# Query rows grouped by product of parts, six and two transfers, maxima paced by scores steps, and idle products in the prologue

## The diff under test

1. The rows are grouped by product first and by half of the heads second: 16 rows for each of the six products. SP sends 6 transfers of 128 KB for a chunk where it sent 12 of 64 KB. The maxima's rows are ordered so that a unit takes 2 transfers where it took 4.
2. in_group and placer are built for the new order: GpSimd's list before the placer has 12 dependent steps where it had 6, with a semaphore of its own (groups_ready) on which DVE's k_set now waits; DVE loses a wait and two small operations.
3. Each max job gets a due step: a unit's jobs are spread evenly, by cost, over the steps between nine steps before the first scores of the unit ahead of it and nine steps before its own. Steps are counted by scores products alone; hin groups don't count.
4. At most one vin product is added at a time, 1.7 apart by the planner's clock.
5. pv of the block before stands ahead of a block's last scores product, not behind it.
6. PE gets 24 products of the identity with itself in the prologue ("warm"): 11 ahead of cond, 2 behind it, 3 behind the transposes of chunk 0, 8 ahead of the placing. Nothing reads them.

```diff
-    KROWS = len(PRODUCTS) * HD
-    MROWS, SROWS = 2 * KROWS, 2 * KROWS + 4
-    LO_ROWS, MID_ROWS = HD, 3 * HD
+    MROWS = len(PRODUCTS) * 2 * HD
+    SROWS = MROWS + 4
+    LO_ROWS, MID_ROWS = 2 * HD, 6 * HD
...
-    MAX_LEAD, MAX_RATE = 9.0, 0.74
+    LEAD = 9
...
+    first_step = [G * first_block[u] for u in order]
+    cost = [0.07 + 0.565 * j[5] * j[7] / CH for j in jobs]
+    due = []
+    for p, u in enumerate(order):
+        mine = [j for j in range(len(jobs)) if jobs[j][0] == u]
+        spent, total = 0.0, sum(cost[j] for j in mine)
+        begin = first_step[p - 1] - LEAD if p else -99
+        for j in mine:
+            due.append(begin + spent / total * (first_step[p] - LEAD - begin))
+            spent += cost[j]
+
     def maxes():
-        while vins and vins[0][0] <= st["now"]:
+        if vins and max(vins[0][0], st["next_vin"]) <= st["now"]:
             emit(vins.pop(0)[1])
-        while st["job"] < len(jobs) and st["spent"] <= st["now"] * MAX_RATE + MAX_LEAD:
+            st["next_vin"] = st["now"] + 1.7
+        while st["job"] < len(jobs) and due[st["job"]] <= st["step"]:
             one_max()
...
-    plan += [("stats", c0), ("silu",), ("norm", c0), ("cond",), ("stats", c1), ("norm", c1)]
-    plan += [("hT", c0), ("q0", c0), ("q_rest", c0, 0), ("q1", c0), ("q_rest", c0, 1), ("k", c0), ("k_rest", c0), ("k_mid", c0), ("v", c0), ("k_set", c0)]
+    plan += [("stats", c0), ("silu",), ("norm", c0), ("warm", 11), ("cond",), ("warm", 2), ("stats", c1), ("norm", c1)]
+    plan += [("hT", c0), ("warm", 3), ("q0", c0), ("q_rest", c0, 0), ("q1", c0), ("q_rest", c0, 1)]
+    plan += [("k", c0), ("k_rest", c0), ("k_mid", c0), ("v", c0), ("k_set", c0), ("warm", 8)]
...
-        for g in GORDER:
+        for i, g in enumerate(GORDER):
+            if n and i == G - 1:
+                plan.append(("pv", n - 1))
+                if blocks[n - 1][3]:
+                    plan.append(("evac", blocks[n - 1][0]))
+                    smalls.append((st["now"] + 1.0, ("oT", blocks[n - 1][0])))
             plan.append(("scores", n, g))
+            st["step"] += 1
             step(STEP)
-        if n:
-            plan.append(("pv", n - 1))
-            if blocks[n - 1][3]:
-                plan.append(("evac", blocks[n - 1][0]))
-                smalls.append((st["now"] + 2.0, ("oT", blocks[n - 1][0])))
...
-                                for hf in range(2):
-                                    r = KROWS * hf + n * HD
-                                    sp.dma_start(qa[r:r + HD, b, :, 2 * t0:2 * t0 + 2 * CH],
-                                                 qp[i][32 * hf:32 * hf + 32, q_no[c] % 2, :, :]).then_inc(q_in[c], 16)
+                                sp.dma_start(qa[2 * HD * n:2 * HD * (n + 1), b, :, 2 * t0:2 * t0 + 2 * CH],
+                                             qp[i][:, q_no[c] % 2, :, :]).then_inc(q_in[c], 16)
...
-                    for hf in range(2):
-                        for a in range(2):
-                            r, s = MROWS + 2 * hf, 8 * (2 * hf + a)
-                            q0 = 2 * (t * P + Q * a)
-                            sp.dma_start(qa[r:r + 2, b, :, q0:q0 + 2 * Q],
-                                         shiftT[s:s + 8, place[u] % 2, :]).then_inc(shift_in[u], 16)
+                    for a in range(2):
+                        q0 = 2 * (t * P + a * Q)
+                        sp.dma_start(qa[MROWS:SROWS, b, :, q0:q0 + P],
+                                     shiftT[16 * a:16 * a + 16, place[u] % 2, :]).then_inc(shift_in[u], 16)
...
-                        own(gp.tensor_scalar(in_group[:, 2:3], rowno[:, :], float(MROWS), None, ALU.is_ge))
-                        own(gp.tensor_scalar(in_group[:, 3:4], rowno[:, :], float(MROWS + 2), None, ALU.is_lt))
-                        own(gp.tensor_tensor(in_group[:, 2:3], in_group[:, 2:3], in_group[:, 3:4], ALU.mult))
-                        own(gp.tensor_scalar(in_group[:, 3:4], rowno[:, :], float(KROWS), None, ALU.is_lt))
-                        own(gp.tensor_tensor(in_group[:, 0:1], in_group[:, 2:3], in_group[:, 3:4], ALU.add))
-                        gp.tensor_scalar(in_group[:, 1:2], in_group[:, 0:1], -1.0, 1.0, ALU.mult, ALU.add
-                                         ).then_inc(rows_ready, 1)
+                        own(gp.memset(in_group[:, 2:9], 1.0))
+                        even = in_group[:, 2:8]
+                        own(gp.affine_select(out=even, in_=even, compare_op=ALU.is_ge, fill=0.0, base=-HD,
+                                             pattern=[[-2 * HD, 6]], channel_multiplier=1))
+                        own(gp.affine_select(out=even, in_=even, compare_op=ALU.is_ge, fill=0.0, base=2 * HD - 1,
+                                             pattern=[[2 * HD, 6]], channel_multiplier=-1))
+                        own(gp.tensor_scalar(in_group[:, 8:9], rowno[:, :], float(MROWS + 2), None, ALU.is_ge))
+                        for n in range(6):
+                            own(gp.tensor_tensor(in_group[:, 8:9], in_group[:, 8:9], in_group[:, 2 + n:3 + n], ALU.add))
+                        own(gp.tensor_copy(in_group[:, 1:2], in_group[:, 8:9]))
+                        gp.tensor_scalar(in_group[:, 0:1], in_group[:, 8:9], -1.0, 1.0, ALU.mult, ALU.add
+                                         ).then_inc(groups_ready, 1)
...
+                    v.wait_ge(groups_ready, 1)
...
+                if kind == "warm":
+                    for i in range(x[1]):
+                        mm(m_bank[NM - 1][:, 0:P], ident[:, :], ident[:, :])
```

More of the change, by code:

```diff
@@ L77, in adaln_attention_moe_kernel @@
     side, smalls, vins = [], [], []
-    st = dict(now=0.0, job=0, spent=0.0, free=0.0, ffn=0, up=0, h_ready={}, down=None)
+    st = dict(now=0.0, step=0, next_vin=0.0, job=0, free=0.0, ffn=0, up=0, h_ready={}, down=None)
     def then(x):
@@ L138, in one_max @@
         st["job"] += 1
-        st["spent"] += 0.07 + 0.565 * jobs[j][5] * jobs[j][7] / CH
         plan.append(("max", j))
@@ L309, in adaln_attention_moe_kernel @@
         ka = sb("ka", [P, 2, B, T], bf16)
-        in_group = sb("in_group", [P, 4], f32)
+        in_group = sb("in_group", [P, 9], f32)
         va = sb("va", [P, NU, 32], f32)
         mn = sb("mn", [P, 2, 2, 2, 2, NPAIR], f32)
-        shift = sb("shift", [P, 2, 4, 2, NPAIR], bf16)
+        shift = sb("shift", [P, 2, 2, 2, 2, NPAIR], bf16)
         shiftT = sb("shiftT", [32, 2, P], bf16)
@@ L341, in adaln_attention_moe_kernel @@
         consts, wk_ready, rows_ready, cleared = sem("consts"), sem("wk_ready"), sem("rows_ready"), sem("cleared")
+        groups_ready = sem("groups_ready")
         placer_ready = sem("placer_ready")
@@ L493, in _ @@
                             for r in range(NPAIR):
-                                rows = placer[:, i, r, :].rearrange("p (f n d) -> p f n d", f=2, d=HD)[:, :, n, :]
+                                rows = placer[:, i, r, 2 * HD * n:2 * HD * (n + 1)].rearrange("p (f d) -> p f d", f=2)
                                 ins = gp.affine_select(out=rows, in_=rows, compare_op=ALU.not_equal, fill=1.0, base=-r,
@@ L606, in _ @@
                     act.wait_ge(small_ready[at[x]], use[x] + 1)
-                    act.wait_ge(rows_ready, 4)
+                    act.wait_ge(rows_ready, 3)
                     if k:
@@ L621, in _ @@
                     if place[u] >= 2:
-                        act.wait_ge(shift_in[order[place[u] - 2]], 64)
+                        act.wait_ge(shift_in[order[place[u] - 2]], 32)
                     act.activation(shiftT[:, place[u] % 2, :], small[at[x]][0:32, 0:P // 2].bitcast(bf16),
@@ L799, in _ @@
                         v.wait_ge(small_ready[at[before]], use[before] + 1)
-                    own(v.tensor_copy(shift[:, s, :, 0, :], whole))
-                    v.tensor_tensor(shift[:, s, :, 1, :], whole, shift[:, s, :, 0, :], ALU.subtract).then_inc(max_split, 1)
+                    own(v.tensor_copy(shift[:, s, :, :, 0, :], whole))
+                    v.tensor_tensor(shift[:, s, :, :, 1, :], whole, shift[:, s, :, :, 0, :], ALU.subtract).then_inc(max_split, 1)
                 elif kind == "oT":
@@ L878, in _ @@
                 kind = x[0]
-                if kind == "cond":
+                if kind == "warm":
+                    for i in range(x[1]):
+                        mm(m_bank[NM - 1][:, 0:P], ident[:, :], ident[:, :])
+                elif kind == "cond":
                     small_free(x)
@@ L966, in _ @@
                     pe.transpose(small[at[x]][0:32, 0:P // 2].bitcast(bf16),
-                                 shift[:, place[u] % 2, :, :, :].rearrange("p x s r -> p (x s r)"), identb[:, :]
+                                 shift[:, place[u] % 2, :, :, :, :].rearrange("p a f s r -> p (a f s r)"), identb[:, :]
                                  ).then_inc(small_ready[at[x]], 1)
@@ L974, in _ @@
                     if first and g == GORDER[0]:
-                        pe.wait_ge(shift_in[u], 64)
```

(1 more changed line is left out.)

16 lines of the change are left out of this document (6 added, 10 removed).

## Where the time went without the edit

| | us |
|---|---|
| median of 3 runs | 462.48 |
| lowest and highest | 461.78, 463.95 |
| profiled execution, whole | 462.68 |
| its span, first to last instruction | 460.9 |

### Profiler output for the unedited kernel

The page is one execution under the profiler, slowest core; times in us unless marked ns, Lnnn a source line. Parts: engine busy times, 40 slices in busy tenths (PEclk is TensorE's granted clock), DMA queues, the critical chain, the costliest instruction groups (busy, mean ns, idle before and its releaser), DMA issues.

```text
span 460.9 us, 6084 instructions
## 1 busy us (share of the span) xinstructions
PE 393.7 (85%) x2049; PEld 176.0 (38%) x2049; DVE 272.2 (59%) x639; ACT 231.0 (50%) x423; POOL 154.5 (34%) x277
## 2 busy tenths in 40 slices
PE   3997585897989995989789999899999998875996
PEld 2353232432436333333236443333543442214542
DVE  4666574475877886556447874788868711113342
ACT  1314263454667864344346553666776564762400
POOL 5905495545550249341207030023109120202000
PEclk9867599797999999798999999999999998995999
DMA  5003700021000440021620000000062000000000
GB/s 138 1 1 50 173 2 1 1 55 18 1 1 1 93 97 2 0 51 19 135 50 25 1 2 0 24 1 1 1 149 40 2 0 6 18 0 2 0 0 23
DMA packets 15934, 13.67 MB, mean 30 GB/s; under 512 B 5728, under 2 KB 11504, under 8 KB 15904
## 3 DMA queue, kind: packets, MB, share of 16 engines
q1 hardware_dynamic: 15488, 12.90, 13.0%
q10 hardware_dynamic: 416, 0.39, 0.3%
HBM read 9.65 MB, written 1.15 MB: 23 GB/s over the span
## 4 chain that ended last, share of the span: by engine, by line
PE 63%; DVE 10%; POOL 9%; SPq 5%; ACT 5%; issue 4%; DMA 3%; POOLq 0%; ACTq 0%; DVEq 0%
PE bank L869 59%; DVE mn L787 5%; POOL xn L473 3%; SPq L391 3%; SPq L409 3%; ACT pr L630 2%; DMA qa<-shiftT 2%; POOL pr L566 2%; PE bank L1039 1%; POOL rstd L464 1%; DVE sl L859 1%; DMA xs<-in_L_attn_x 1%; POOL sl L559 1%; PE bank L899 1%; DVE q_left L745 1%
## 5 line engine op out<-in xcount | busy, mean ns | idle before, releaser
L787 DVE TENSOR_REDUCE mn<-bank 128x1 f32<-128x512 f32 (+6 forms) x304 | 179.2, 628 | 77.4 <-PE bank L869 76.9
L630 ACT ACTIVATE pr<-bank 128x512 f32<-128x512 f32 x288 | 159.5, 599 | 114.1 <-PE bank L869 113.4
L869 PE MATMUL bank<-qa,ka 100*128 100x512 bf16 x288 | 112.0, 398 | 19.2 <-DMA qa<-shiftT 15.5
L869 PE MATMUL bank<-ka,qa 96*128 96x512 bf16 (+7 forms) x384 | 112.3, 335 | 10.6 <-DVE sl L859 7.3
L566 POOL TENSOR_SCALAR_AFFINE_SELECT pr<-pr 128x256 f32<-128x256 f32 x128 | 49.2, 427 | 172.7 <-ACT pr L630 172.5
L869 PE MATMUL bank<-pr,va 128*32 128x512 f32 x576 | 80.9, 635 | 4.2 <-POOL pr L566 4.0
L869 PE MATMUL bank<-hT_parts,up_parts 128*128 128x512 f32 x216 | 68.3, 443 | 0.1
L869 PEld LDWEIGHTS bank<-qa,ka 100*128 100x128 bf16 x288 | 28.4, 101 | 103.6 <-ACT pr L630 37.7
L869 PEld LDWEIGHTS bank<-ka,qa 96*128 96x128 bf16 x384 | 36.1, 103 | 45.0 <-DVE mn L787 14.4
L869 PEld LDWEIGHTS bank<-hT_parts,up_parts 128*128 128x128 f32 x216 | 40.0, 197 | 17.6 <-issue 8.8
L859 DVE TENSOR_TENSOR sl<-sl,bank 128x512 f32<-128x512 f32 x36 | 24.7, 685 | 25.9 <-PE bank L869 20.4
(11 more groups left out here) (139 smaller groups left out, 309.2 us busy)
## 6 DMA issues: line engine op xcount, KB each, us to landing
comb_wide<-comb_rows SPq DMA_DIRECT2D x6, 1024.0 KB, 10.1
qa<-qp SPq DMA_DIRECT2D x36, 64.0 KB
xs<-in_L_attn_x SPq DMA_DIRECT2D x4, 256.0 KB, 5.2
qa<-shiftT SPq DMA_DIRECT2D x64, 2.0 KB
out_x<-xs SPq DMA_DIRECT2D x4, 256.0 KB, 3.1
sl<-in_L_ffn_e_win SPq DMA_DIRECT2D x1, 512.0 KB, 3.9
sl<-in_L_ffn_e_vin SPq DMA_DIRECT2D x1, 512.0 KB, 5.6
w_out<-in_L_ffn_e_wout SPq DMA_DIRECT2D x1, 512.0 KB, 5.5
```

The costliest lines, as they stand in the source:

```text
L630: act.activation(pr[:, n % NPB, g, :], s_bank[in_s[x] % NS][:, :], ACT.Exp, scale=SCALE).then_inc(s_read, 1)
L787: v.tensor_reduce(mn[:, place[u] % 2, part, hf, a, r:r + n], m_bank[k % NM][:, 0:n * w].rearrange("p (n w) -> p n w", w=w), AX.X, ALU.max, ...
L869: return pe.matmul(out, lhsT, rhs, start=start, stop=stop, skip_group_check=True)
```

## Expected

TensorE's work plus its 67.2 us of idle time was taken to bound the kernel. Gains 6.8 + 5.9 + 10.1 + 4.0 = 26.8, less 4.0 + 1.0, made 21.8: 462.5 - 21.8 = 440.7 us, range 430 to 453.

## On the chip

Faster: a run takes 2.7% less time than it did.

| | us |
|---|---|
| the changed kernel, median of 4 runs | 449.92 (448.61 to 452.19) |
| the kernel before, median beside it | 462.44 (461.78 to 463.95) |
| ratio, 95% interval | 0.973 (0.968 to 0.978) |
| predicted | 440.7 (430 to 453), faster 0.91 |
| profiled execution, its span | 452.19, 450.5 |

The change made the kernel faster by 12.5 us, a little more than half of the 21.8 of the sum; 449.9 is near the 450.5 of rival A. The profiled execution is the slowest of its four.

The account below looks back on a forecast made before the run.

Parts of the forecast that it names:

- rival A: Stalls partly re-absorbed: DVE or GpSimd is next behind each and the clock falls elsewhere; 12 gained, 450.5 us, chance 0.24.
- 12.7 predicted: Fewer transfers on the SP queue remove stall and cold clock at unit 1 (6.8 us) and unit 9 (5.9).
- Rival C: Issues take 1.42 us, so six hold the queue like twelve; units 1 and 9 keep their 12.7; 453.5 us, chance 0.05.
- 10.1 less 4.0 of DVE's debt: Pacing gains 8.1 of stalls and 2.0 of clock; max jobs moved out of hin stretches cost 4.0 of 15.7.
- so the stalls of units 3, 11 and 6 go: 3.96 + 1.3 + 2.85 = 8.1: With maxima due nine steps earlier, TensorE's waits before these units' first scores vanish, 8.1 us gained.
- The 7.3 us for gated tiles: TensorE's four waits for a tile that DVE multiplies, 7.3 us, stay, since GpSimd's norms stay ahead of the gates.
- My lower end: Lower end of the pacing gain, 0 us: if DVE is late instead, the stalls only change their name.
- 1.0 predicted: Moving pv one scores group earlier makes TensorE want GpSimd's masks earlier: between -1 and +2 us, taken as 1.0 cost.
- 4.0 predicted: Idle products in the prologue keep TensorE's clock up, so placing ends at 23.7 against 27.7: 4.0 us gained.
- Warm, 24 x 0.24 = 5.8 us bring it to 23.7: Prologue: placer ready at 17.9, then 24 placing products at 2.4 GHz end at 23.7, 4.0 us gained.
- B: No DVE debt: hin stretches shorten, all else holds, 4 us of gated-tile waits go too; 31 gained, 431.5 us, chance 0.12.
- D: Slower: DVE becomes the bound behind the hin stretches; 483 us at worst, 473 at half, chance 0.05.

Follow-up runs that it names:

- e2: The changed kernel with each transfer split by halves of the heads again, 12 and 4 transfers, row order kept: 456.3 us, ratio to the kernel before 0.984.
- e5: The kernel before with the grouped rows and the 6 and 2 transfers alone: 449.7 us, ratio 0.966.
- e3: The changed kernel with the old pacing rule for the maxima, all else as changed: 451.8 us, ratio to the kernel before 0.971.
- e12: The kernel before with the new pacing of the maxima alone (oT at 1.0 with it): 462.4 us, ratio 0.984.
- e4: The changed kernel with pv behind the block's last scores product again: 450.8 us, ratio to the kernel before 0.973.
- e10: e9 with the gates moved into the prologue, ahead of the maxima of unit 0: 440.6 us, ratio to the kernel before 0.949.
- e9: The kernel of e5 with the placer built first on GpSimd and the 24 idle products: 445.7 us, ratio to the kernel before 0.958.
- e1: The changed kernel without its 24 idle products: 458.5 us, ratio to the kernel before 0.982.
- e11: e9 without its idle products: 449.8 us, ratio to the kernel before 0.967.
- e6: The kernel before with the 24 idle products alone: 460.4 us, ratio 0.988.
- e8: The changed kernel with GpSimd building the placer ahead of in_group: 450.1 us, ratio to the kernel before 0.966.
- e7: The changed kernel with 18 instead of 8 idle products ahead of the placing: 449.9 us, ratio to the kernel before 0.967.

## Afterwards

### Why the prediction was right in places and wrong in others

- **The transfers: right, 12.7 predicted.** Alone they are worth 15.7 us by the ratio (0.034 x 462.4) and 12.0 by the profiles (460.9 to 448.9); taken out of the change 5.1 (e2), where the stalls that come back are 4.1 and not 7.5. Rival C is out. e2 splits the transfers in issues and, with it, in the engines that each is spread over, so it doesn't tell the two apart; but for the shift transfers the landing hardly changed (e5), and the issues did. SP's rows of the changed kernel, which answer to the earlier trace rows:

```profile
38.27 1.90 SPq L403 DMA_DIRECT2D qa<-qp  x3
...
44.45 1.37 SPq L419 DMA_DIRECT2D qa<-shiftT  x2
```

  An issue of twice the bytes takes 0.63 and a shift issue 0.69. By place I was off, so that 12.0 is near 12.7 is in part luck: from unit 0 to unit 2 the transfers alone gave 3.8 us and not 6.8 (21.8 before, 18.0 after), unit 9 and the stage behind it gave 3.2, not 5.9 (unit 8 to 10: 18.0 before, 14.8), and units 3, 11 and 6, at which I had given the transfers nothing, gave 3.6 of their 8.1.

- **The pacing: wrong, and the main miss.** 10.1 less 4.0 of DVE's debt was 6.1; undone, it costs nothing (e3), and alone it gives 1.6 to 7.6 (e12: by medians, by ratio). So the size may be right for the pacing by itself; wrong was to add it to the transfers, which had taken 3.6 of its 8.1 already. The step that failed is "so the stalls of units 3, 11 and 6 go: 3.96 + 1.3 + 2.85 = 8.1" as a gain. The stalls went, and in their place came waits for maxima (+7.6) and masks (+4.2); the second are not all the pacing's, since e3 without it still has 5.1 of them. The 7.3 us for gated tiles, which I left standing, fell to 1.9, and to 1.7 by the pacing alone (e12); that too brought no time in the whole (e3 has 2.9 of it and is as fast). My lower end named it: "if DVE is late instead, the stalls only change their name". I set the debt against DVE's share behind the hin stretches, where it is 6.92 of 8 in the changed kernel (154 to 162), little over the 6.80 of the earlier trace rows. The new stalls lie where DVE has something else in its list with a GpSimd or PE consumer waiting: statistics and the copy of gw at 52 to 60, routing at 171 to 177. At these two places it is the order in one queue that decides, not the share of a stage.

- **The place of pv: 1.0 predicted, 0 measured** (e4). Moving the gates removes the mask waits (e10, on e9, whose pv is in the old place); with pv alone back in its old place they are 7.9 (8.2 with it moved).

- **The idle products and the prologue: 4.0 predicted, about 4 measured for the idle products** (0.009, 4.1 us, by the ratios of e1 and the changed kernel and of e11 and e9; alone 5.8, e6; by e1's median 8.6), but not by the route that I gave. "Warm, 24 x 0.24 = 5.8 us bring it to 23.7" fails in the changed kernel's profile, where unit 0 starts 2.2 late. Two steps failed. The in_group steps end 1.24 later than before (12.31), for which I had 1.83; but the selects took 5.88 instead of 3.84. Usually one takes 0.16 (3.84 / 24, or 0.19 with the overlap of its neighbours). One took 1.17 us beside DVE's L762, which has two inputs from SBUF, one 0.65 beside L774, which has two as well, and one 0.63 beside L761, a cast with one input; each ended within 0.1 us of DVE's end. They make 1.9 of the 2.0 us, and two of 0.26 and 0.30 beside L781 the rest. In e1 it is two, 1.17 and 0.63 beside the same L762 and L761, and 5.25 is 1.41 over 3.84. In the kernel before it was another small operation that met the same DVE instruction (1.13 here, 0.19 in the changed kernel, where the same operation, L519, meets none):

```profile
17.38 1.22 DVE L751 TENSOR_TENSOR qp<-q_left,qp 64x1024 bf16<-64x1024 f32 x1
...
17.52 1.13 POOL L504 TENSOR_TENSOR gs<-mod,gs 128x2 f32<-128x2 f32 x1
```

  and e8, in which the selects end first, has 3.84 again. So where GpSimd's work lies beside DVE's sets its price. The Trainium skill (GPSIMD Engine Reference, "1. Specifications") says that GpSimd shares its SBUF interfaces with VectorE and contends with DVE instructions that have two SBUF inputs or run in a two-port mode; the rows of L762 and L774 agree with the first, and in which mode L761 ran no row shows. The second step is the clock: PE stood from 17.00 to 19.45 for the placer and placed at 1.2 GHz in this profile; in e4's and e7's it stood 1.46 and 0.22 and placed at 2.4 GHz.

- **The clock, which the sum mixed with the stalls.** By the recorded clock, in the kernel before (beside e1 to e4) 2 x (1 - 0.927) x 461 = 67 us of an execution pass at 1.2 GHz; and in the changed kernel 2 x (1 - 0.944) x 448 = 50. Half of the difference, 8.5 us, is the clock's part of the gain by this count, and the cycles' 427.6 - 423.3 = 4.3 the rest, with the doubt on the early record that is named above. I predicted 11.3 from clock (2.0, 3.3, 2.0 and 4.0) and 10.5 from waits: by this count work and waits together gave less than half of the 10.5. Rival A ("partly re-absorbed", 450.5) is what happened in the main; B is out, since PE's waits were renamed, and D is out, since the kernel got faster and DVE's share behind the first hin stretch is 6.92 of 8.

The whole change (0.973) is no better than its transfers (0.966). Without idle products, the transfers with the new pacing (and its vin and pv rules) have 0.982 (e1) and with the old 0.966 (e5), and these intervals are apart; the cycles are 420.4 and 422.0, the clock 0.924 and 0.943. So there the new rules save perhaps 1.6 us of work and waiting and come with a clock that is 0.019 lower, and the idle products buy 0.009 of the ratio back. Why the clock comes out lower with them is open, and so is which of two times an execution of e1 or e12 takes.

### What to carry to other kernels

When a stall is removed by doing something earlier, look at what stands in the same queue right behind it and who waits for that; a share of 60%, or 85% in a stage, didn't tell it here. And ask of each gain in a sum whether another part of the change takes it already. Move the small operation with the long tail (here the gates, worth 0.009 of the ratio in e10) out of the crowded place first. And when executions of one kernel differ, compare span x granted clock: it helps to tell less work from a better clock, where the recorded clock can be believed.

### What the runs showed of the hardware

- One program has executions of 452 and of 460 us (e1) and of 455 and 464 (e12) with cycles that differ by 1.3% at most (420.6 to 426.0 in e12) and not in the direction of the time: the granted clock, 0.936 against 0.918 and 0.94 against 0.91, goes with the difference. So part of what an edit seems to give can be how often its executions get the higher clock.
- The recorded clock can read 1.00 where durations say 1.2 GHz: four q products of the kernel before take 3.67 us, those of the changed kernel 1.93.
- An issue on SP takes 0.63 us for 128 KB, 0.69 for 4 KB and 0.51 for 256 KB: for the transfers of this change their number counts, not their size. It is no rule for all: three issues of 512 KB at 45.87, 46.35 and 47.71 in the changed kernel took 0.44, 1.31 and 2.05. While the 128 KB transfers run, the DMA share is 0.87, where it was 0.45:

```profile
91.00:93.00 2.00, 1.30 (x12) 0.60 (x9) 1.93 (x7) 0.62 (x2) 0.38 (x1) 1.00 0.87 149
```

  By the Trainium skill (DMA: Bandwidth & Descriptors, "Why a DMA increments its semaphore by 16 and not by 1") a transfer from 64 rows to 16 goes to 16 engines where one from 32 rows to 8 goes to 8. The rows agree: the share is the mean over the core's 16 engines, so that 8 can't make 0.87, and 0.45 is what 8 can make.
- A small operation of GpSimd took 1.13 to 1.17 us instead of 0.16 to 0.19 beside a DVE instruction of 1.22 to 1.25 with two SBUF inputs, and 0.63 to 0.65 beside one of 0.69 to 0.74, once a cast with one input: until DVE's was done. Other DVE instructions in the same stretch, with an input from PSUM (L756, L770), left the selects at 0.19.
